# Three attention layers rewritten from whole-tile scores with turned probabilities to strip scores in two orientations

### Which function is being tuned?

```python
# layer 0: attention inside 14x14 windows of the padded image, relative positions, then an MLP
xn = layer_norm(x, w, b)                      # padded with zeros to 28x28, cut into 4 windows
attn = (q * scale) @ k.T                      # 196 x 196 per window and head
attn = softmax(attn + rel_h[..., None] + rel_w[..., None, :])
x = x + (attn @ v) @ proj_w + proj_b
x = x + gelu(layer_norm(x) @ fc1_w + fc1_b) @ fc2_w + fc2_b
# layer 1: group norm, attention over all 256 tokens of the image, relative positions
x = x + attention(group_norm(x), rel_pos_h, rel_pos_w)
# layer 2: causal attention (256 tokens per image as the kernel handles them), then 8 experts, top 2
t = t + causal_attention(layer_norm(t))
t = t + experts(layer_norm(t))
# layer 3: attention, then a routed block with an attention of its own ("layer 4" in the kernel)
t = t + attention(layer_norm(t))
t = t + routed_block(layer_norm(t))
```

### What does the change do?

Layers 0 to 2 now use `paired` as well, which is generalised for positions, padding and the causal mask. A unit is two heads; layer 0 has two kinds of units, `pads` (the edge queries against the padding keys) and `full` (all 256 keys in window order, with masked other windows). The two row groups of the position table become one strip of 32 rows per head. The second scores of a unit come `lag` score pieces behind the first: 5 in layer 0, 3 elsewhere. Probabilities are no longer transposed nor copied; the negated row maxima are transposed instead and added to the queries as a 17th row, as in stage B. `slot` goes; strings give the order, with letters S (scores of one unit and second scores of an earlier one), T (maxima turned), V (values), c (a piece of the other image's chain) and n (a piece of the next turn's layer 0).

```diff
-TURN_LAG, PV_LAG = 2, 4
-        self.tiles = [(h, e) for h in range(HEADS) for e in range(2)] if pad else [(h, 0) for h in range(HEADS)]
+        kinds = ("pads", "full") if pad else ("full",)
+        self.units = [(kind, 2 * s + k) for s in range(QUADS) for kind in kinds for k in range(2)]
+        self.per = 2 * len(kinds)
+        self.lag = 5 if pad else 3
+START_A = "SnSnSnSnTSnSnSnSnTSnSnVSnSTSSVSSSV"
+WITH_A1_L0 = "ScScScScTScccScScScTScScVScScTScScVScScScVc"
+WITH_A1_L1 = "ScScTScScTScccScVcTScSVcScVcccccccc"
+WITH_A2 = "ScScTScSTScSVTcScSVcScV"
+WITH_A3_L2 = "ScnSncTScSTScSVTcScnSVnSnVnnnnnn"
+WITH_A3_L0 = "ScnSncScScTScScnSSnTSnSnVSnSnTSnSnVSnSSV"
...
-    run(q, L0, 1, a1(q, 0), 12)
-    run(q, L1, 0, a1(q, 1), 12)
-    run(q, L1, 1, a2(q, 0), 7)
-    run(q, L2, 0, a2(q, 1), 7)
+    run(q, L0, 1, WITH_A1_L0, c=a1(q, 0))
+    run(q, L1, 0, WITH_A1_L1, c=a1(q, 1))
+    run(q, L1, 1, WITH_A2, c=a2(q, 0))
+    run(q, L2, 0, WITH_A2, c=a2(q, 1))
+    run(q, L2, 1, WITH_A3_L2, c=a3(q, 0), n=first(q, 0) if more else None)
...
+                def first_scores(unit, at):
+                    kind, i = unit
+                    s = i // 2
+                    for j in range(2):
+                        r0 = 32 * (2 * (i % 2) + j)
+                        r, rr = slice(r0, r0 + HD), slice(r0, r0 + 32)
+                        if kind == "pads":
+                            o = ps[:, j, 0:NPAD]
+                            if at == 0:
+                                last = mm(o, qb[r, im, s, 128:NTOK], kpad[r, s, :], True, False)
+                            else:
+                                last = mm(o, relt[rr, im, s, 128:NTOK], epad[rr, :], False, True)
+                            continue
+                        half = at // 2 if l.rel else at
+                        hs = slice(half * 128, half * 128 + 128)
+                        o = ps[:, j, half * NTOK:(half + 1) * NTOK]
...
+                        elif l.rel and at % 2:
+                            last = mm(o, relt[rr, im, s, hs], es[l.name][rr, :], False, True)
+                        else:
+                            last = mm(o, qb[r, im, s, hs], kb[r, im, s, :], True, not l.rel)
+                    return last
+                def second_scores(unit, at):
...
+                        if kind == "pads":
+                            ks = slice(half * BLOCK, (half + 1) * BLOCK)
+                            o = ps[0:BLOCK, 2 + j, half * EDGE:(half + 1) * EDGE]
+                            if at % 2 == 0:
+                                last = mm(o, kpad[r, s, ks], qm[r, s, INNER:], True, False)
+                            else:
+                                last = mm(o, epad[rr, ks], relt[rr, im, s, INNER:], False, True)
+                            continue
...
+                        elif l.rel and at % 2:
+                            last = mm(o, es[l.name][rr, hs], relt[rr, im, s, :], False, True)
+                        else:
+                            last = mm(o, kb[r, im, s, hs], qm[r, s, :], True, not l.rel)
+                    return last
...
                 def scores(k):
+                    front = l.units[k] if k < n else None
+                    b = k - l.lag
+                    back = l.units[b] if b >= 0 else None
+                    if front and k and q.behind("max_done", k):
+                        pe.wait_ge(*q.to("max_done", k))
+                    if back:
+                        if q.behind("shift_done", b // l.per + 1):
+                            pe.wait_ge(*q.to("shift_done", b // l.per + 1))
+                        if b and q.behind("exp_done", b):
+                            pe.wait_ge(*q.to("exp_done", b))
+                    if l.causal:
+                        masks(front, back)
+                    parts1 = 0 if not front else 2 if front[0] == "pads" or not l.rel else 4
+                    parts2 = 0 if not back else 4 if l.rel else 2
+                    for at in range(max(parts1, parts2)):
+                        if at < parts1:
+                            last = first_scores(front, at)
+                            if at == parts1 - 1:
+                                last.then_inc(*q.adds("sc_mm"))
+                        if at < parts2:
+                            last = second_scores(back, at)
+                            if at == parts2 - 1:
+                                last.then_inc(*q.adds("st_mm"))
...
+                def masks(front, back):
+                    wide = [128, 2, 128]
+                    for j in range(2):
+                        if front is not None:
+                            pe.matmul(ps[:, j, :].rearrange("p (f k) -> p f k", f=2)[:, :, 0:128], ident16[:, :],
+                                      tri16[:, :].unsqueeze(1).to_broadcast(wide), start=True, stop=False,
+                                      skip_group_check=True)
...
```

More of the change, by code:

```diff
@@ L21 @@
 from contextlib import ExitStack
-from itertools import chain
 import numpy as np
@@ L220, in play, with start_a, round_a @@
             next(sides[piece], None)
+def start_a(q, run, jobs):
+    first, a1, a2, a3 = jobs
+    for _ in first(q, 0):
+        pass
+    run(q, L0, 0, START_A, n=first(q, 1))
+def round_a(q, run, jobs, more):
+    first, a1, a2, a3 = jobs
+    run(q, L0, 1, WITH_A1_L0, c=a1(q, 0))
[3 more added lines that the diff above has]
+    run(q, L2, 1, WITH_A3_L2, c=a3(q, 0), n=first(q, 0) if more else None)
+    if more:
+        run(q, L0, 0, WITH_A3_L0, c=a3(q, 1), n=first(q, 1))
+    else:
+        for _ in a3(q, 1):
+            pass
 def start_b(q, run, jobs):
@@ L442, in mm @@
                 return pe.matmul(o, w, m, start=start, stop=stop)
[L444 to L513, removed]
-                        for k in range(8):
-                            at = 8 * half + k
-                            last = pe.matmul(ow[:, :, :, k], rwt[:, 1, at % l.rel, :], qi[:, :, :, at],
-                                             start=k == 0, stop=True, skip_group_check=True)
-                        last.then_inc(*q.adds("rel_mm"))
-                    yield
@@ L731, in turn_back @@
-            def turn_back(q):
-                pe.wait_ge(*q.next("at_ready"))
-                for i in range(2):
-                    for s in range(QUADS):
-                        last = pe.transpose(ps[:, 6 + i, s * 128:(s + 1) * 128], ou[:, s, i * 128:(i + 1) * 128],
-                                            ident[:, :])
-                last.then_inc(*q.adds("back_mm"))
-                yield
-                pe.wait_ge(*q.next("div_done"))
-                turn_over(q, [att[:, i, :] for i in range(2)])
-                yield
@@ L771, in gate_logits @@
-            def gate_logits(q, w, im):
-                n = w.shape[2]
-                wait_xt(q)
-                for i in range(2):
-                    t0 = im * NTOK + i * 128
-                    for c in range(2):
-                        last = mm(ps[:, 6, i * n:(i + 1) * n], xt[0:CH, c, t0:t0 + 128], w[:, c, :], c == 0, c == 1)
-                last.then_inc(*q.adds("gate_mm"))
-                yield
-            def side_a0(q, im):
-                yield
-                pe.wait_ge(*q.next("rows_ready"))
-                turn_over(q, rows(xn, im))
-                yield
-                yield from qkv(q, L0, im)
@@ L850, in value_rows, with qkv_a @@
                 return last
+            def qkv_a(q, l, im):
+                xi = xt[:, :, im * NTOK:(im + 1) * NTOK]
+                xk = xp if l.pad else xi
+                quad_b(l, xi, 0, 6, 0)
+                quad_b(l, xi, 1, 6, NTOK).then_inc(*q.adds("q01_mm"))
+                yield
+                quad_b(l, xi, 2, 7, 0)
+                quad_b(l, xk, 3, 7, NTOK).then_inc(*q.adds("q2k0_mm"))
+                yield
+                pe.wait_ge(*q.next("q01_ready"))
+                quad_b(l, xk, 4, 6, 0)
+                quad_b(l, xk, 5, 6, NTOK).then_inc(*q.adds("k12_mm"))
+                yield
+                pe.wait_ge(*q.next("q2k0_ready"))
+                value_rows(l, xk, 7).then_inc(*q.adds("v_mm"))
+                yield
+                if l.rel:
+                    rwt = relw[l.name]
+                    if l.pad:
+                        pe.wait_ge(ld_rel, 16 * len(loads_rel))
+                    qi = (qn if l.pad else qt[:, im]).rearrange("p s (h w) -> p s h w", h=HH)
+                    for half in range(2):
+                        pe.wait_ge(*q.next("v_ready" if half else "k12_ready"))
+                        o = ps[:, 6 + half, 0:QUADS * 128].rearrange("p (s h w) -> p s h w", s=QUADS, h=8)
+                        for k in range(8):
+                            at = 8 * half + k
+                            last = pe.matmul(o[:, :, k, :], rwt[:, 0, at % l.rel, :], qi[:, :, at, :],
+                                             start=k == 0, stop=True, skip_group_check=True)
+                        last.then_inc(*q.adds("rel_mm"))
+                        yield
```

(206 more changed lines are left out.)

958 lines of the change are left out of this document (312 added, 646 removed).

### What did one profiled run look like?

One profiled execution on the slowest core, in us unless ns is written; L12 is line 12 of the kernel. 1 busy time (PEld: TensorE's weight loads), 2 busy tenths in 40 slices (PEclk: granted clock), 3 DMA queues, 4 the chain that ended last, 5 costly groups with the idle time before them and its releaser, 6 DMA issues.

```text
span 2662.1 us, 36729 instructions
## 1 busy us (share of the span) xinstructions
PE 2530.7 (95%) x14536; PEld 1685.8 (63%) x14536; DVE 940.4 (35%) x2575; ACT 744.1 (28%) x1505; POOL 93.0 (3%) x144
## 2 busy tenths in 40 slices
PE   2999999999999999999999997999998899999998
PEld 2566666656666656666666664676766576666766
DVE  1233333423343423343433333112121454545353
ACT  0222233222233212233223242222122243333332
POOL 0000000000000000000000000000000000001010
PEclk9699998969997969997999998999999698899978
DMA  2110000000000000000000020000000000000000
GB/s 78 49 50 7 1 1 1 1 2 1 1 1 1 1 2 1 1 1 1 1 1 1 1 78 18 0 0 0 0 1 27 5 1 7 1 7 1 1 7 7
DMA packets 8138, 24.32 MB, mean 9 GB/s; under 512 B 1113, under 2 KB 5692, under 8 KB 7267
## 3 DMA queue, kind: packets, MB, share of 16 engines
q1 hardware_dynamic: 7972, 21.98, 2.6%
HBM read 20.41 MB, written 1.57 MB: 8 GB/s over the span
## 4 chain that ended last, share of the span: by engine, by line
PE 60%; issue 33%; DVE 3%; ACT 2%; DMA 1%; POOL 1%; SPq 0%; POOLq 0%; DVEq 0%; ACTq 0%
PE ps L442 53%; PE ps L596 2%; DVE neg L1641 1%; DMA lw<-in_lw 1%; POOL rstd L1398 1%; ACT ring L1195 1%; PE ps L687 1%; PE ps L516 1%; PE ps L451 1%; PE ps L915 1%; PE ps L835 0%; PE ps L951 0%; PE ps L512 0%; PE ps L737 0%; PE ps L861 0%
## 5 line engine op out<-in xcount | busy, mean ns | idle before, releaser
L1167 ACT ACTIVATE ring<-ps,negmax 128x256 f32<-128x256 f32 (+3 forms) x672 | 266.7, 442 | 732.8 <-DVE negmax L1602 732.6
L442 PE MATMUL ps<-kz,qt 64*128 64x256 f32 (+3 forms) x1536 | 436.5, 411 | 14.3 <-DVE relt L1572 4.8
L1602 DVE TENSOR_REDUCE negmax<-ps 98x2 f32<-98x392 f32 (+2 forms) x480 | 219.3, 475 | 594.1 <-PE ps L442 593.8
L442 PE MATMUL ps<-rw,relt 128*128 128x256 f32 (+3 forms) x1248 | 366.6, 382 | 0.7 <-ACT xt L1273 0.7
L442 PEld LDWEIGHTS ps<-kz,qt 64*128 64x128 f32 (+2 forms) x1536 | 204.7, 188 | 151.2 <-issue 117.7
L442 PE MATMUL ps<-xt,rw 96*128 96x512 f32 (+1 forms) x704 | 273.4, 540 | 0.9 <-DVE xt L1970 0.9
L442 PEld LDWEIGHTS ps<-rw,relt 128*128 128x128 f32 (+2 forms) x1248 | 164.0, 172 | 162.9 <-issue 155.2
L442 PE MATMUL ps<-ring,v 128*32 128x256 f32 (+3 forms) x1728 | 237.4, 371 | 0.9 <-ACT ring L1195 0.4
L442 PEld LDWEIGHTS ps<-xt,rw 96*128 96x128 f32 (+1 forms) x704 | 132.2, 191 | 118.5 <-issue 114.8
L596 PE MATMUL ps<-ident,ring 128*128 128x128 f32 (+3 forms) x1344 | 196.6, 267 | 0.0
L442 PE MATMUL ps<-xt,lw 97*128 97x256 f32 x768 | 190.5, 402 | 4.8 <-ACT xp L1096 2.5
(11 more groups left out here) (232 smaller groups left out, 2559.6 us busy)
## 6 DMA issues: line engine op xcount, KB each, us to landing
rw<-in_moe SPq DMA_DIRECT2D x1, 3072.0 KB, 18.3
lw<-in_lw SPq DMA_DIRECT2D x3, 727.5 KB
lw<-in_moe SPq DMA_DIRECT2D x1, 1920.0 KB, 22.4
out<-xall SPq DMA_DIRECT2D x4, 384.0 KB, 2.6
lw<-in_lwb SPq DMA_DIRECT2D x1, 1455.0 KB
xall<-in_x SPq DMA_DIRECT2D x1, 1152.0 KB, 48.4
lw<-in_moe SPq DMA_DIRECT2D x1, 1152.0 KB, 5.3
rw<-in_ffn SPq DMA_DIRECT2D x1, 1152.0 KB
```

Of the source, the lines that this page charges most:

```text
L442: return pe.matmul(o, w, m, start=start, stop=stop)
L1167: ins = act.activation(p[0:m, i % P_RING, at:at + k], bank[0:m, at:at + k], ACT.Exp, bias=negmax[0:m, i % P_RING, c:c + 1])
L1602: ins = dve.tensor_reduce(negmax[0:m, i % P_RING, c:c + k], z, AX.X, ALU.max, negate=True)
```

### How fast was the old version?

| | before |
|---|---|
| time, median of 3 runs (lowest to highest) | 2652.99 us (2636.46 to 2661.47) |
| the profiled execution: time, span | 2664.01 us, 2662.1 us |
| TensorE busy | 2530.7 us, 95% of the span |
| VectorE busy | 940.4 us, 35% |
| ScalarE busy | 744.1 us, 28% |
| GpSimd busy | 93.0 us, 3% |
| mean granted TensorE clock | 0.922 |
| chain that ended last | TensorE 60%, issue 33%, VectorE 3% |

### What did the forecast say?

The prediction took TensorE as the bound where the change acts. Per image, 41 us saved less 8 us and 3 us given back was taken as net 30 us, 240 us for eight images: 2410 us, range 2310 to 2520.

### Did it help?

New time over old: 1.0144, so slower.

The changed kernel takes 2681.89 us (median of 10 runs, 2675.24 to 2696.47), the kernel before 2644.73 us in the runs beside it (2632.08 to 2665.02). The ratio is 1.0144, 95% interval 1.01 to 1.0187: slower by 1.4%, where 2410 us was forecast.

What follows compares the result with a forecast made beforehand.

Steps and rivals of the forecast that it cites:

- The work that goes away: Layers 0 to 2: removed transposes and wide score matmuls, replaced by strips at 146 ns, save 41 us per image.
- The waits: First three layers: maxima and exponentials between single-buffered score pieces, and uncovered chain tails, give back 8 us per image.
- The clock: First three layers: a lower clock gives back 3 us per image.
- The forecast's way to the other side: Score strips overlap only half as well beside position strips, 220 ns each: 2730 us; slower by over 1% given 0.05.

### Why was the prediction wrong?

The change was forecast to take 2410 us and took 2682 us, 1.4% more than the kernel before. **The main cause is TensorE's granted clock.** In the first three layers it fell from 0.93 to 0.65 of full speed, mostly to the lower of the two levels, 1.2 GHz, because over half of the new score matmuls read only 16 or 17 of 128 rows (the position strips read 32), where the old ones read 64 or 128. With only these strips widened to 32 rows, the added rows being zero in one operand, the clock there was 0.80 and the kernel took 2481 us, with the same instructions, columns and order: 201 us less, of the 272 us by which the forecast was missed.

- **The work that goes away: right in kind, too small in size.** The forecast took 41 us per image, 328 us in all, off the layers, from strips at 146 ns of busy share each. At full clock an instruction of 256 columns starts every 53 ns where four strips run side by side and every 110 ns where two do; at the lower level it is every 106 and 213 ns. Busy time times clock in the three layers fell from 1410 to 952 us of full-clock work. At the clock of before, 0.93, the busy time would have fallen by 1515.84 - 952/0.93 = 492 us.
- **The waits: right in size, at this clock.** The forecast gave 8 us per image, 64 us in all, for maxima and exponentials between score pieces and for uncovered chains. TensorE's idle time in the three layers went from 17 to 85 us, 68 us more. With the strips widened to 32 rows, and the clock at 0.80, it was 119 us, of which 17.5 us were one wait for a DMA; so at the clock that the forecast had in mind its 64 us would probably have been too few.
- **The clock: this step failed.** The forecast allowed 3 us per image, 24 us in all, for a lower clock, and gave no row for that size. The busy time of the layers at 0.65 is 1464 us, where 952/0.93 = 1024 us would have been: 440 us. The three terms, -492 + 68 + 440 = +16 us, split the 16 us by which the layers became longer in the profiled execution; they are made to add up and do not check each other. Without the third the kernel would have taken about 2220 us (an estimate, 2645 - 492 + 68), below the forecast's range: the saving was taken too small as well. The price of the strips was read from the strip stage that the kernel already had, which is granted 0.93 in the stretch of 2340 to 2500 us with strips of the same 16 and 17 rows. There the order of the pieces has, besides projections, dummy matmuls of 128 rows (24 of their instructions in that stretch), and the new orders have none. The forecast did not ask what held the clock there; that it was these is not shown, since no run took them out.
- **The forecast's way to the other side was a different one.** It was strips that overlap only half as well, 220 ns each, for 2730 us. By busy share the strips did cost 208 to 252 ns, so the number looks like that story. It holds in part: where first or second scores run alone, near half of the score instructions by the distance between the two sets, only two strips overlap, and four instructions start every 0.44 us at full clock instead of every 0.21 us. But this is within the 952 us of full-clock work, far less than before, and the order was the same in the run with 32-row strips that was 201 us faster. At half the clock the starts are twice as far apart, with four strips (0.43 us) as with two (0.85 us): that, and not lost overlap, is the loss.

Gaps in TensorE's work do not explain the clock. From 1068 to 1078 us of the changed kernel TensorE was busy 5.00 of every 5.00 us and was granted 0.50; from 908 to 933 us, again without idle time, the clock rose from 0.50 to 1.00 and fell back to 0.50. Dummy matmuls put behind the score pieces settle it: on 128 rows they raised the clock of the three layers from 0.65 to 0.78 and brought the kernel to 2598 us, though they are added work; with the same columns at the same places on 32 rows the clock stayed at 0.64 and the kernel took 2797 us. The Trainium skill, "TensorE: Matmul & The Clock Gate", section "Part 1: The HAM clock gate", gives the two levels of 1.2 and 2.4 GHz and says that activity releases the lower one; the trace agrees on the levels (0.50 and 1.00 in stretches of 5 us). The Trainium skill, on the same page, section "HAM oscillation — how this bites in real kernels", puts the falls down to idle gaps of TensorE; here the measurement differs, since the clock stayed low and also fell with no idle time at all. The Trainium skill, "TensorEngine Tiling (Array Packing)", section "Theoretical Speedup", gives up to 4x where the small dimension is at most 32; the trace roughly agrees at full clock with four strips: 53 ns per strip instruction against 227 ns for one of 256 columns over 97 rows (24 of them took 5.45 us in the run with 32-row strips).

What stays open: with 32-row strips the clock is still 0.80 and not 0.93, and with 128-row dummy matmuls added to them 0.86, at the same time of 2488 us. So part of the work that was saved is still paid back in clock, and which matmuls hold it down there was not separated. The distances between the two score sets, which leave near half of the score instructions on two strips, were not tried alone. The causal layer's stretches were granted 0.75 to 0.85 for one of its two images, more than the padded layer's 0.58 to 0.67 in the same turns; its masks are matmuls over 128 rows, but its other image, with the same masks and other work between the pieces, was granted 0.56 to 0.61, so the masks alone are not the reason.

### What carries over to other kernels?

Matmuls on few rows can be cheap at full clock and still hold the clock down: before work is moved to narrow strips, read the granted clock of the stretch, and ask what holds it up there. Where the operand tile has zero rows next to the used ones, let the matmul read them too: a strip of 32 rows took as long here as one of 16 at the same clock, and the change was worth 201 us of 2682. A busy share per instruction that went up does not tell lost overlap from a lower clock; the distances between the starts of like instructions, set beside the clock of the same microseconds, do.

### What did the runs show of the hardware that was not expected?

- Rows that hold zeros in one operand raised the granted clock of the three layers: 0.65 with 16 and 17 rows, 0.71 with the first scores on 32, 0.80 with both sets on 32, at 952, 955 and 969 us of full-clock work.
- Between 908 and 933 us of the changed kernel TensorE's clock rose from 0.50 to 1.00 and fell back to 0.50, and the engine had no idle time.
- Added work made the kernel faster: 240 dummy matmuls of 128 rows took it from 2682 to 2598 us, and 480 to 2584 us.
- The kernel before pays for the clock too. Its padded layer's run over the same 575 instructions took 89.53 us at a clock of 1.00 and 114.15 us at 0.78 in another turn:

```profile
157.81:247.34 89.53, 89.53 (x575) 58.87 (x576) 30.88 (x91) 24.21 (x56) 2.01 (x2) 1.00 0.06 23
...
535.53:649.68 114.15, 112.24 (x575) 70.57 (x575) 31.70 (x92) 24.21 (x55) 2.01 (x2) 0.78 0.00 1
```
